# The gate's projection of one batch row set ahead of the delta products, in a gated delta-rule layer with its feed-forward

## The diff under test

The gate's projection becomes a function of the batch row. Row 0 is issued ahead of the loop of the two delta products, row 1 behind it, where both were before.

```diff
+                def project_gate(b):
+                    bank = claim(f"g{b}", chain, build)
+                    if first(chain) and b == 0:
+                        wg_hi_done.wait(pe, group(chain), 1)
+                        wg_lo_done.wait(pe, group(chain), 1)
+                    parts = [(x_part(x, chain, k, HALO, P)[:, b], w[:, k])
+                             for k in range(KT) for x, w in ((x_hi, wg_hi), (x_lo, wg_hi), (x_hi, wg_lo))]
+                    for n, (x, w) in enumerate(parts):
+                        last = mm(bank[:], lhsT=x, rhs=w, start=n == 0, stop=n == len(parts) - 1)
+                    last.then_inc(g_ready.sem, 1)
+
...
                         last.then_inc(qs_ready.sem, 1)
+                    project_gate(0)
                     for b in range(B):
 
                         tts_done.wait(pe, chain, b + 1)
...
                         last.then_inc(delta_ready.sem, 1)
-                    for b in range(B):
-
-                        bank = claim(f"g{b}", chain, build)
-                        if first(chain) and b == 0:
-                            wg_hi_done.wait(pe, group(chain), 1)
-                            wg_lo_done.wait(pe, group(chain), 1)
-                        parts = [(x_part(x, chain, k, HALO, P)[:, b], w[:, k])
-                                 for k in range(KT) for x, w in ((x_hi, wg_hi), (x_lo, wg_hi), (x_hi, wg_lo))]
-                        for n, (x, w) in enumerate(parts):
-                            last = mm(bank[:], lhsT=x, rhs=w, start=n == 0, stop=n == len(parts) - 1)
-                        last.then_inc(g_ready.sem, 1)
+                    project_gate(1)
```

## The program it belongs to

```python
def step(Sstate, inp):
    q_t, k_t, v_t, a_t, b_t = inp
    Sstate = Sstate * a_t[..., None, None]
    v_pred = jnp.einsum('bhk,bhkv->bhv', k_t, Sstate)
    delta = (v_t - v_pred) * b_t[..., None]
    Sstate = Sstate + jnp.einsum('bhk,bhv->bhkv', k_t, delta)
    o_t = jnp.einsum('bhk,bhkv->bhv', q_t, Sstate)
    return (Sstate, o_t)
...
_, o = jax.lax.scan(step, S0, (tfirst(q), tfirst(k), tfirst(v), tfirst(alpha), tfirst(beta)))
g = (x @ g_w.T).reshape(B, S, H, DV)
o = o * jax.lax.rsqrt(jnp.mean(o * o, axis=-1, keepdims=True) + EPS) * out_norm_w
o = o * jax.nn.silu(g)
return o.reshape(B, S, H * DV) @ o_w.T
```

## Where the time went without the edit

| what | value |
|---|---|
| median of 3 runs | 690.68 us (690.58 to 692.47) |
| the profiled execution: own time | 692.28 us |
| the profiled execution: span | 690.4 us |
| mean granted TensorE clock | 0.969 |
| busy PE / DVE / ACT / POOL | 633.1 / 577.4 / 440.5 / 340.8 us |
| share of the chain that ended last: DVE / PE / issue / ACT | 41% / 40% / 9% / 6% |

### Its profile

The page is one execution under the profiler, slowest core; times in us unless marked ns, Lnnn a source line. Parts: engine busy times, 40 slices in busy tenths (PEclk is TensorE's granted clock), DMA queues, the critical chain, the costliest instruction groups (busy, mean ns, idle before and its releaser), DMA issues.

```text
span 690.4 us, 13264 instructions
## 1 busy us (share of the span) xinstructions
PE 633.1 (92%) x4278; PEld 538.7 (78%) x4278; DVE 577.4 (84%) x1484; ACT 440.5 (64%) x1484; POOL 340.8 (49%) x382
## 2 busy tenths in 40 slices
PE   6429899999999999999999999999999999999995
PEld 6327788878787788787878887878778776789995
DVE  2987979999899999998998999989999996456553
ACT  2325368786685786866756878667578786554432
POOL 5253362827292827271927282729382826063432
PEclk9977989999999999999999999999999997899999
DMA  7110001010010010100100100000000040000000
GB/s 260 50 32 0 1 2 32 1 47 1 1 32 0 2 31 2 47 2 1 32 1 1 32 1 1 1 1 1 1 0 1 2 184 1 1 1 2 16 16 31
DMA packets 5092, 15.11 MB, mean 22 GB/s; under 512 B 800, under 2 KB 2848, under 8 KB 4512
## 3 DMA queue, kind: packets, MB, share of 16 engines
q1 hardware_dynamic: 5024, 14.27, 6.0%
HBM read 13.22 MB, written 1.05 MB: 21 GB/s over the span
## 4 chain that ended last, share of the span: by engine, by line
DVE 41%; PE 40%; issue 9%; ACT 6%; POOL 2%; DMA 1%; DVEq 0%; POOLq 0%; ACTq 0%; SPq 0%
DVE conv L1231 10%; DVE zprod L1279 8%; PE bank L787 6%; DVE zsub L1283 4%; PE bank L569 4%; PE bank L504 3%; PE bank L721 3%; PE bank L807 3%; ACT R L852 3%; PE bank L486 3%; PE bank L671 2%; PE bank L709 2%; PE bank L678 2%; PE bank L737 2%; PE bank L587 2%
## 5 line engine op out<-in xcount | busy, mean ns | idle before, releaser
L1658 POOL TENSOR_TENSOR gated<-O,gated 128x512 f32<-128x512 f32 x32 | 40.7, 1292 | 201.2 <-DVE O L1417 153.5
L1231 DVE SCALAR_TENSOR_TENSOR conv<-bank,w_conv,conv 128x256 f32<-128x256 f32 x288 | 122.7, 476 | 2.3
L1279 DVE TENSOR_TENSOR zprod<-sub,zsub 128x16 f32<-128x16 f32 (+14 forms) x240 | 79.9, 333 | 4.7
L886 ACT ACTIVATE conv<-bank,w_conv 128x256 f32<-128x256 f32 x96 | 43.3, 470 | 56.9 <-PE bank L486 55.5
L486 PE MATMUL bank<-xs_hi,w_hi 128*128 128x264 f32 x192 | 62.2, 324 | 1.8 <-DVE v_tok L1344 1.6
L1633 POOL TENSOR_TENSOR sub<-coef 128x256 f32<-128x256 f32 (+1 forms) x64 | 60.4, 964 | 0.0
L1283 DVE TENSOR_REDUCE zsub<-zprod 128x8 f32<-128x16 f32 (+14 forms) x240 | 54.1, 225 | 5.2
L486 PE MATMUL bank<-xs_lo,w_hi 128*128 128x264 f32 x192 | 56.9, 296 | 0.0
L486 PE MATMUL bank<-xs_hi,w_lo 128*128 128x264 f32 x192 | 56.4, 294 | 0.0
L1685 POOL TENSOR_TENSOR Ll<-R,Lh 128x256 fp32r<-128x256 f32 x32 | 23.6, 737 | 39.2 <-ACT Lh L1129 39.2
L1611 POOL TENSOR_TENSOR spread<-gc,cst 128x256 f32<-128x256 f32 x32 | 19.1, 618 | 45.2 <-DVE gc L1315 45.2
(11 more groups left out here) (190 smaller groups left out, 2132.2 us busy)
## 6 DMA issues: line engine op xcount, KB each, us to landing
w_raw<-wqkvT SPq DMA_DIRECT2D x4, 768.0 KB, 4.4
wg_raw<-wgT SPq DMA_DIRECT2D x4, 512.0 KB, 3.6
wo_raw<-owT SPq DMA_DIRECT2D x4, 512.0 KB, 3.6
x_T<-xT SPq DMA_DIRECT2D x1, 1032.0 KB, 4.9
x_res<-xtok SPq DMA_DIRECT2D x2, 512.0 KB, 6.0
ff_all<-wgateT SPq DMA_DIRECT2D x1, 1024.0 KB, 4.8
ff_all<-wupT SPq DMA_DIRECT2D x1, 1024.0 KB, 8.1
ff_all<-wdownT SPq DMA_DIRECT2D x1, 1024.0 KB, 10.0
```

What stands on the lines that cost most here:

```text
L886: fn(conv[:, m], view[:, :, HALO:XW], ACT.Copy, scale=w_conv[:, bj * TILES + m, TAPS - 1:TAPS])\
L1231: stt(out=conv[:, m], in0=view[:, :, HALO - i:XW - i], scalar=w_conv[:, bj * TILES + m, TAPS - 1 - i:TAPS - i], in1=conv[:, m], op0=ALU.mu ...
L1279: tt(out=zprod[:, :, :, 0:t + 1], in0=sub[:, :, :, t, 0:t + 1], in1=zsub[:, :, :, 0:t + 1], op=ALU.mult).then_inc(z_prod.sem, 1)
L1658: tt(out=gated[:, b], in0=O[:, b], in1=gated[:, b], op=ALU.mult).then_inc(og_done.sem, 1)
```

## A guess before measuring

TensorE and VectorE were taken to alternate at the end of the chain. From 690.7 us, +2.3 (second chunks), +1.2 (first) and -0.7 (third), fourth about even, were summed to about 693.3 us; range 689.5 to 697.5.

## Timing with the edit

Run time went up by 0.75%.

| what | before | after |
|---|---|---|
| median, 7 runs each | 690.58 us (687.58 to 692.47) | 695.72 us (692.26 to 697.35) |
| ratio to before, 95% interval | | 1.0075 (1.0046 to 1.0105) |
| the profiled execution: own time / span | 692.28 / 690.4 us | 694.89 / 693.0 us |
| mean granted TensorE clock of that execution | 0.969 | 0.955 |
| share of the chain that ended last: DVE / PE / ACT | 41% / 40% / 6% | 32% / 49% / 9% |

The kernel is 0.75% slower, about 5.1 us.

What follows compares the result with a forecast made beforehand.

Steps and rivals of the forecast that it cites:

- Second chunks: Second chunk of each group: VectorE waits 0.5 to 0.6 us for the gate's late tanh; four steps, about +2.3 us.
- First chunks: First chunk of each group: gated product moves by nearly all of 1.39 us, 0.3 us net each; four, +1.2 us.
- Third chunks: Third chunk of each group: moved projection fills TensorE's 1.27 us idle before delta; 0 to -0.3 us each, about -0.7 together.
- The strongest way to faster: Third chunks: filled 1.27 us puts TensorE ahead for good, about 687 us; chance 0.17 for faster by over 0.3%.

## Afterwards

### Why the prediction was right, and where it was too small

The main cause of the measured outcome, 0.75% slower (695.72 us against 690.58), is that VectorE waits for the tanh of the gate: 11.0 us in the profile after against 6.3 before. The moved projection makes delta late, ScalarE copies delta before it takes the tanh, and VectorE's chain needs the gated product. Moving just that tanh ahead of the copies, with TensorE's order left as changed, brought the kernel to 1.0015 of before (0.9989 to 1.0041). Making just the tanh about 1.9 us late in first and second chunks, with TensorE's order as before, gave 1.0103 (1.0056 to 1.0151).

**Slower, by this chain: right.** The forecast was 693.3 us with a range of 689.5 to 697.5, and named VectorE's wait behind the copies as the largest term. Its terms add up to 693.5, not 693.3, which changes nothing. That a forecast of +2.7 us came as near to +5.1 us as it did is in part luck: among the steps, one term that was too large (second chunks) made up for a gain that did not come (third chunks).

**Second chunks, about 0.57 us each: right in kind, some 40% too large.** The steps became 0.39 and 0.42 us longer in the groups that ran at full clock. The forecast moved the tanh by the whole 1.39 us of one row's projection. In the second chunk of the third group, measured from the end of VectorE's last `HT` product (387.22 before, 389.98 after), delta came about 1.4 us later, but the tanh only 1.2 us (at 391.06 before and 395.02 after): before, ScalarE was still scaling `O` when delta was ready, so about 0.2 us of the lateness fell into time that ScalarE needed anyway.

**First chunks, 0.3 us net each: near in size (0.40 us at full clock), for a wrong reason.** The forecast read from one first chunk that the gated product follows the tanh at once, and set 1.39 us against slack behind it. That chunk ran into a stretch of half clock. In the first chunk of the second group, at full clock, there is room before the gated product:

```profile
216.78 1.31 ACT L1051 ACTIVATE gated<-bank 128x512 f32<-128x512 f32 x2
218.47 0.68 DVE L1400 SCALAR_TENSOR_TENSOR gated<-gated,bank 128x512 f32<-128x512 f32 x1
```

The tanh of row 0 began 1.69 us ahead of the gated product and takes 0.60 us, so the room was some 1.1 us. Counted from the start of the step the tanh came 1.38 us later; VectorE waited 0.31 us for it, and the step grew by 0.40 us.

**Third chunks, a gain of 0.7 us together: wrong, it was nothing.** The pause of 1.27 us was filled, yet VectorE had caused it and did not become earlier; TensorE met VectorE again in the next step, at the products with `W`, and paused 0.60 us there. With the move made in third and fourth chunks only, the ratio to before was 0.9998 (0.9971 to 1.0026); in the last group's third chunk of that run the late tanh was waited for, 1.49 us against 0.39, which cost about 0.5 us net.

**The part of the loss that no term of the sum holds.** Eight first and second chunks at about 0.4 us make 3.2 us of the 5.1; this is an estimate, as only three of the eight ran undisturbed at full clock in both traces. Where the other 1.9 us come from is not shown. The candidate is TensorE's clock, which the forecast left out: stretches in which the granted clock is at its lower level, 1.2 GHz. Between 100 and 610 us the profiled execution after has six such stretches of some 3.4 us; the one before has one of that length and one of 13.7 us. In the first chunk of the fourth group after, the transposes of the finished output and `g0` run slowly one after the other, both ahead of delta: from the first matmul of `g0` to delta's start it took 2.31 us (492.88 to 495.19) against about 1.5 at full clock, VectorE waited 1.51 us, and the step took 33.01 us, 1.08 more than a first chunk of the same kernel at full clock. But the order before was no better armed: with a stretch of half clock in the third group's first chunk its delta products took 3.17 us (1.95 at full clock), and though VectorE did not wait for the tanh, that step and the next were 1.06 us longer together. So a stretch in a first chunk cost about the same with either order, and a loss by the clock there would need more stretches.

Six of seven runs after had a mean clock of 0.952 to 0.958, with 695.9 us in the mean; six of the 42 runs of before that were taken beside the experiments had such a clock, with 693.1 us. By these the loss at like clock is about 2.7 us, near the 3.2 us of the steps. That is a hint and no proof, since runs of before with one mean clock (0.969 to 0.970) lay anywhere from 687.6 to 692.8 us. With the tanh ahead of the copies the mean clock was 0.952 to 0.976, below 0.958 in three of ten runs. That the low clock comes along with VectorE's waiting would fit these numbers, but no run isolates it, and why the clock falls where it does was not settled.

**The strongest way to faster, TensorE ahead for good by the filled pause, about 687 us: did not come.** It needed TensorE to be the one that VectorE waits for at the products with `W` that come next, and it was the other way round: TensorE waited 0.60 us for VectorE there.

The Trainium skill's page "PSUM — Partial Sum Buffer" (section "Engine vs sequencer instructions") says that ScalarE's queue is a strict first-in-first-out queue. The trace agrees: after the change `g0` was ready at 391.13 and ScalarE was idle until 392.05, yet the tanh started at 395.02, behind the copies.

### What to carry to other kernels

Here a product made earlier on one engine was worth nothing, since its consumer sat behind other work in the program order of the next engine: move the consumer along with the producer, or leave both. Before work is put ahead of a product, follow that product's readers to the engine on the chain; filling a pause that the engine on the chain had itself caused gained nothing here. Read slack from several steps at full clock, since one step in a half-clock stretch shows other slack than its siblings.

### What the runs showed of the hardware

TensorE's granted clock fell to its lower level although the engine was hardly idle. These are windows of the kernel after, just before a fall and in it (columns: length, busy time of TensorE's matmuls, of its weight loads, of VectorE, ScalarE and GpSimd with their instructions, granted clock, DMA share, GB/s):

```profile
487.90:491.30 3.40, 3.36 (x23) 2.48 (x22) 3.32 (x9) 2.44 (x8) 1.90 (x2) 1.00 0.00 0
...
491.30:494.70 3.40, 3.40 (x12) 2.65 (x12) 3.17 (x12) 2.13 (x5) 0.00 (x0) 0.50 0.00 0
```

In the first, TensorE was busy for 3.36 of 3.40 us, with the end of the q·k products, four matmuls of 256 columns, sixteen of 64 columns over 2.0 us and the first of eight transposes. The same stretch of work in the kernel before, also busy for 3.36 us, was not followed by a fall; the whole step around it kept the full clock:

```profile
484.60:488.00 3.40, 3.36 (x24) 2.57 (x23) 3.26 (x11) 2.80 (x9) 1.52 (x2) 1.00 0.00 0
```

The Trainium skill's page "TensorE: Matmul & The Clock Gate" (section "What's actually happening") lists the lower level as the state of an idle engine. This trace differs: the longest pause of TensorE between 484 us and the fall was 0.31 us, so here the measurement decides.
